# A second neighbour sum whose one-hot matrices are widened by ScalarE instead of being compared out by VectorE

## The chip, the core and the metric

One Trainium2 chip, one of its cores. The metric is the device time of one execution in microseconds (us), the median of several runs. The kernel is one program that computes a whole graph network with four blocks; the change touches one stage of it.

## The reference, cut to what matters

The graph has 3125 nodes of 256 features and 53125 directed edges. Four blocks follow one another, each on `relu(layernorm(x))` and each added back to `x`. The stage at hand is the second block's sum:

```python
def _L1_gnn_ref(x, edge_index, W, b):
    h = x @ W
    ...
    norm = dinv[row] * dinv[col]
    msg = h[row] * norm[:, None]
    out = jax.ops.segment_sum(msg, col, num_segments=n)
    return jax.nn.relu(out + b)
```

The same stage prepares something for the fourth block, the code of every edge's attributes:

```python
enc = jax.nn.relu(edge_attr @ edge_W.T + edge_b).reshape(-1, H, D)
```

## The kernel before, in words

The edges are sorted by destination and cut into 464 tiles of 128 (`NT`), each inside one block of 128 destination nodes. Four tiles are a group, so 116 groups. Before this stage the scaled features `h` have been written to `rows` in DRAM, one row of 256 floats per node.

`gather_sum` (stage name `L1s`) goes through the groups with five engines, each running its own list and waiting on semaphores:

- **GpSimd (POOL)** issues, per tile, an indirect DMA that gathers 128 rows of 1 KB into `L1s_rows` (line 1284). Eight groups of buffers form a ring; before a group it waits until the sums of the group eight before it are done.
- **VectorE (DVE)** makes a group's one-hot matrices in `mark` (line 1294): it compares the numbers 0 to 127 with the local destination of every edge, 128x512 at once, into one of three buffers `L1s_hot`. It adds each pair of tiles' sums from PSUM to the target (`add`, line 1304) and takes each pair's edge codes out of PSUM (`shift`, line 1310). `mark(n + 3)` stands at the end of group n.
- **TensorE (PE)** multiplies the one-hots with the gathered rows (`total`, line 1352) and, between these, a block of edge fields with the wide encoding matrix (`encoded`, line 1341).
- **SyncE (SP)** loads edge fields (line 1371) and stores each group's codes to `code_rows`, 512 KB a group (line 1378). Its DMAs leave in the order of its list; a wait at the head holds all behind it.
- **ScalarE (ACT)** has no work in this stage.

At the start of the stage VectorE makes three groups of one-hots, then `place` in three small steps, then the wide matrix: `wide[:, t, :] = encode * place[:, t]` for 32 values of t, in one instruction of 128x8192 (line 1321), then a memset of the target (line 1323). TensorE waits for the whole wide matrix before its first instruction.

An earlier stage (`L0s`) has already written the one-hots of all tiles as bytes to `hot_rows` in DRAM, where the later attention stages (`L2a`, `L3a`) read them back, 256 KB for four groups (line 1473), and widen them to float with ScalarE (line 1715).

Of the kernel before, what the change touches and what calls it, by code (L numbers as in the profile page):

```python
# [6 lines left out]
U8 = mybir.dt.uint8  # L7
ALU = mybir.AluOpType
ACT = mybir.ActivationFunctionType
AX = mybir.AxisListType  # L10

P = 128
# [3 lines left out]
D = 256  # L16
# [14 lines left out]
NT = 2 * NPR  # L31
U = 5
WT = 16
WP, WQ, WG = WT // 2, WT // 4, NT // WT
RQ = 10
CH = NT // 4
FT = P // 4
# [6 lines left out]
def wait(eng, sem, value):  # L44

    if isinstance(value, int) and value <= 0:
        return
    eng.wait_ge(sem, value)  # L50
    if not isinstance(value, int):
        eng.nop(nofuse=True)


def at(tensor, index):

    if isinstance(index, int):
        return tensor[:, index, :]
    return tensor[:, bass.ds(index, 1), :].rearrange("p a b -> p (a b)")


def spread(ap, axis, count):

    shape = list(ap.shape)
    shape.insert(axis, count)
    return ap.unsqueeze(axis).broadcast_to(shape)


def load_blocks(nc, engine, c, first, count):

    _, blocks = nc.values_load_multi_w_load_instructions(
        c.block_i[0:1, bass.ds(first + GP, count)], engines=[engine], min_val=0, max_val=NB - 1,
        skip_runtime_bounds_check_because="the table of blocks holds none above NB - 1")
    return blocks
# [1183 lines left out]
def gather_sum(nc, c, name, table, target, encode, offset):  # L1258

    ring, hots_held, held = 8, 3, 3
    with Stage(nc, name) as st:
        rows = [st.sb(f"rows{s}", [P, 4, D]) for s in range(ring)]
        hot = [st.sb(f"hot{s}", [P, 4, P]) for s in range(hots_held)]
        sums = [st.ps(f"sums{s}", [P, 512]) for s in range(held)]
        fields = [st.sb(f"fields{s}", [P, P]) for s in range(2)]
        wide, place = st.sb("wide", [P, FT, D]), st.sb("place", [P, FT])
        spread_out = st.sem("spread_out")
        code = [st.sb(f"code{s}", [P, 4, D]) for s in range(2)]  # L1270
        code_ps = [st.ps(f"code_ps{s}", [P, 2, D]) for s in range(2)]
        landed = [st.sem(f"landed{s}") for s in range(ring)]
        hot_ready, sums_ready, added, cleared, coded, code_ready = (
            st.sem(x) for x in ("hot_ready", "sums_ready", "added", "cleared", "coded", "code_ready"))
        code_stored, fields_landed = ([st.sem(f"{x}{s}") for s in range(2)] for x in ("code_stored", "fields"))
        block = st.block()

        @block.gpsimd
        def _(pool):
            for n in range(NT // 4):  # L1280
                wait(pool, sums_ready, 2 * (n - ring + 1))
                for u in range(4):
                    t = 4 * n + u
                    pool.indirect_dma_start(rows[n % ring][:, u, :], None, table,  # L1284
                                            bass.IndirectOffsetOnAxis(ap=c.index[:, t:t + 1], axis=0)
                                            ).then_inc(landed[n % ring], 16)
            for s in range(ring):
                pool.wait_ge(landed[s], 64 * len(range(s, NT // 4, ring)))

        @block.vector  # L1290
        def _(dve):
            def mark(n):
                wait(dve, sums_ready, 2 * (n - hots_held + 1))
                dve.tensor_tensor(hot[n % hots_held][:, :, :], spread(c.count[:, :], 1, 4),
                                  spread(c.local[:, 4 * n:4 * n + 4], 2, P), ALU.is_equal).then_inc(hot_ready, 1)

            def add(j, b):
                wait(dve, sums_ready, j + 1)
                if j:
                    wait(dve, added, j)  # L1300
                else:
                    wait(dve, cleared, 1)
                to = at(target, b)[:, 0:D]
                dve.tensor_tensor(to, to, sums[j % held][:, 0:D], ALU.add).then_inc(added, 1)

            def shift(j):
                wait(dve, coded, j + 1)
                if j % 2 == 0 and j >= 4:
                    wait(dve, code_stored[j // 2 % 2], 16 * (j // 4))
                dve.scalar_tensor_tensor(code[j // 2 % 2][:, j % 2 * 2:j % 2 * 2 + 2, :], code_ps[j % 2][:, :, :],  # L1310
                                         0.0, spread(offset, 1, 2), ALU.max, ALU.add).then_inc(code_ready, 1)

            for n in range(hots_held):
                mark(n)
            dve.tensor_tensor(place[:, :], c.ident[:, 0:FT], c.ident[:, FT:2 * FT], ALU.add).then_inc(spread_out, 1)
            dve.wait_ge(spread_out, 1)
            dve.tensor_tensor(place[:, :], place[:, :], c.ident[:, 2 * FT:3 * FT], ALU.add).then_inc(spread_out, 1)
            dve.wait_ge(spread_out, 2)
            dve.tensor_tensor(place[:, :], place[:, :], c.ident[:, 3 * FT:4 * FT], ALU.add).then_inc(spread_out, 1)
            dve.wait_ge(spread_out, 3)  # L1320
            dve.tensor_tensor(wide[:, :, :], spread(encode, 1, FT), spread(place[:, :], 2, D), ALU.mult
                              ).then_inc(spread_out, 1)
            dve.memset(target[:, :, :], 0.0).then_inc(cleared, 1)
            for n in range(NT // 4):
                if n % 4 == 0:
                    blocks = load_blocks(nc, mybir.EngineType.DVE, c, 2 * n, 8)
                shift(2 * n)
                add(2 * n, blocks[2 * n % 8])
                shift(2 * n + 1)
                add(2 * n + 1, blocks[2 * n % 8 + 1])  # L1330
                if n + hots_held < NT // 4:
                    mark(n + hots_held)

        @block.tensor
        def _(pe):
            def encoded(j):
                if j < NT // 2:
                    g = 2 * j // FT
                    wait(pe, fields_landed[g % 2], 64 * (g // 2 + 1))
                    wait(pe, code_ready, j - 1)  # L1340
                    pe.matmul(code_ps[j % 2][:, :, :].rearrange("p k d -> p (k d)"), fields[g % 2][:, :],
                              wide[:, 2 * j % FT:2 * j % FT + 2, :].rearrange("p t d -> p (t d)"), start=True, stop=True
                              ).then_inc(coded, 1)

            def total(j):
                n = j // 2
                wait(pe, hot_ready, n + 1)
                wait(pe, landed[n % ring], 64 * (n // ring + 1))
                wait(pe, added, j - held + 1)
                for k in range(2):  # L1350
                    u = j % 2 * 2 + k
                    last = pe.matmul(sums[j % held][:, 0:D], hot[n % hots_held][:, u, :], rows[n % ring][:, u, :],  # L1352
                                     start=k == 0, stop=k == 1)
                last.then_inc(sums_ready, 1)

            pe.wait_ge(spread_out, 4)
            encoded(0)
            for n in range(NT // 4):
                encoded(2 * n + 1)
                total(2 * n)  # L1360
                encoded(2 * n + 2)
                total(2 * n + 1)

        @block.sync
        def _(sp):
            def load_fields(g):
                own = slice(g * FT, min((g + 1) * FT, NT))
                if g * FT < NT:
                    wait(sp, coded, (g - 1) * FT // 2)
                    for f in range(4):  # L1370
                        sp.dma_start(fields[g % 2][f * FT:f * FT + own.stop - own.start, :], c.field_rows[f, own, :]
                                     ).then_inc(fields_landed[g % 2], 16)

            load_fields(0)
            load_fields(1)
            for n in range(NT // 4):
                sp.wait_ge(code_ready, 2 * n + 2)
                sp.dma_start(c.code_rows[:, 4 * n:4 * n + 4, :], code[n % 2][:, :, :]).then_inc(code_stored[n % 2], 16)
                if n % (FT // 4) == FT // 4 - 1:
                    load_fields(n // (FT // 4) + 2)  # L1380
            for s in range(2):
                sp.wait_ge(code_stored[s], 16 * (NT // 8))
# [1714 lines left out]
```

## Time and profile before

| what | us |
|---|---|
| median of 3 runs (5543.01 to 5557.91) | 5550.05 |
| profiled execution, its own time | 5545.85 |
| its span from first to last instruction | 5544.2 |
| stage `L1s`, from its first to its last instruction | 1222.3 to 1830.4 |
| busy over the whole span: PE, PEld, DVE, ACT, POOL | 4197.0, 3343.1, 3813.0, 1625.0, 3340.8 |

PE is TensorE's matmuls and PEld its weight loads; POOL's busy time here is the issuing of indirect DMAs. The granted clock is the share of TensorE's full 2.4 GHz. An entry "idle before" names what ended the time in which an engine did nothing; "issue" stands for nothing that the profile shows. A busy share over the whole span mixes stages with different limits, so the rows below come from this stage alone unless they say otherwise.

### The profile page before, as it was taken

To read this page: it belongs to the slowest core of one execution; us is meant where nothing else is said; L and a number is where in the kernel's file an instruction comes from. 1 tells how busy PE (TensorE), PEld (TensorE's weight loads), DVE (VectorE), ACT (ScalarE), POOL (GpSimd) and SP (SyncE) were. 2 spreads that over 40 slices of the span, in tenths; PEclk is the share of its full clock that TensorE was granted. 3 is DMA by queue.
4 is the path that set the end of the run, shared out by engine and by line. 5 is a ranking of instruction groups with operands and counts; after the bars stand their busy time and mean duration, and the time that the engine had idled before them with its cause. 6 is when DMAs were issued, how large, how long until landed. Compare 5 with 4: busy or idle time off the path is not lost. (4 is left out here: it accounts for less than half of the span.)

```text
span 5544.2 us, 68390 instructions
## 1 busy us (share of the span) xinstructions
PE 4197.0 (76%) x19108; PEld 3343.1 (60%) x19108; DVE 3813.0 (69%) x8691; ACT 1625.0 (29%) x3882; POOL 3340.8 (60%) x3108
## 2 busy tenths in 40 slices
PE   4666656367777678887987888799788888868886
PEld 4544445354444566666886666688666667756665
DVE  6644444275555569998536999853599996679998
ACT  3433333230000332222343222234322223522221
POOL 2388888717777467775136777513677760067775
PEclk9888888789999889998998999899899989989998
DMA  4488788736666477886027788612677862077775
GB/s 159 101 123 122 121 123 124 109 115 209 207 205 208 161 240 242 241 245 194 27 78 222 238 244 241 189 47 78 211 240 243 240 192 71 18 220 236 233 240 167
DMA packets 508432, 959.72 MB, mean 173 GB/s; under 512 B 85845, under 2 KB 298019, under 8 KB 507250
## 3 DMA queue, kind: packets, MB, share of 16 engines
q0 software_dynamic: 224512, 549.90, 39.5%
q1 hardware_dynamic: 283426, 404.92, 22.8%
q8 instruction: 168, 2.75, 0.2%
q14 instruction: 198, 1.62, 0.1%
q10 hardware_dynamic: 128, 0.52, 0.0%
HBM read 718.56 MB, written 236.50 MB: 172 GB/s over the span
## 5 line engine op out<-in xcount | busy, mean ns | idle before, releaser
L1458 POOL DMA_INDIRECT L2a_rows<-kv_rows,typed_index x960 | 953.6, 993 | 292.5 <-issue 292.5
L1763 PE MATMUL L2a_sums<-L2a_weighted,L2a_hot 128*128 128x264 f32 x2784 | 806.1, 437 | 199.0 <-DVE L2a_weighted L1613 175.0
L866 POOL DMA_INDIRECT sum_rows<-L0s_rows,L0s_row_of x464 | 730.7, 1575 | 153.1 <-issue 119.5
L1763 PEld LDWEIGHTS L2a_sums<-L2a_weighted,L2a_hot 128*128 128x128 f32 x2784 | 566.6, 213 | 342.8 <-DVE L2a_weighted L1613 199.0
L1752 PE MATMUL L2a_query<-x,L2a_turned 128*128 x2784 | 711.2, 406 | 60.3 <-ACT L2a_turned L1707 34.2
L1752 PEld LDWEIGHTS L2a_query<-x,L2a_turned 128*128 128x128 f32 x2784 | 572.5, 207 | 174.1 <-issue 80.3
L1284 POOL DMA_INDIRECT L1s_rows<-rows,index x464 | 460.1, 992 | 270.4 <-issue 133.5
L1458 POOL DMA_INDIRECT L3a_rows<-feature_rows,index x464 | 482.0, 1039 | 154.4 <-issue 154.1
L1001 PE MATMUL L0s_message<-features,L0s_share 128*128 x928 | 311.7, 495 | 304.4 <-ACT L0s_share L966 304.4
L1458 POOL DMA_INDIRECT hold<-kv_rows,typed_index x432 | 426.7, 988 | 178.0 <-issue 178.0
L2288 POOL TENSOR_SCALAR L2d_here<-hold,mask 128x256 f32<-128x256 f32 x200 | 183.1, 934 | 540.8 <-DVE hold L2364 392.8
L1715 ACT ACTIVATE L2a_hot<-L2a_hot 128x512 f32<-128x512 uint8 x348 | 218.8, 630 | 820.4 <-PE L2a_sums L1763 820.4
L1001 PEld LDWEIGHTS L0s_message<-features,L0s_share 128*128 128x128 f32 x928 | 216.7, 244 | 383.7 <-issue 347.3
L1517 DVE TENSOR_REDUCE L2a_score<-L2a_prods 128x32 f32<-128x1024 f32 x348 | 416.8, 1198 | 0.4
L900 DVE TENSOR_TENSOR L0s_hot<-count,early 128x512 f32<-128x512 f32 x116 | 80.7, 696 | 425.7 <-ACT L0s_hot L979 421.7
L1511 DVE TENSOR_TENSOR L2a_prods<-L2a_query,L2a_rows 128x1024 f32<-128x1024 f32 x240 | 291.6, 1215 | 111.7 <-DMA L2a_rows<-kv_rows,typed_index 99.1
L1352 PE MATMUL L1s_sums<-L1s_rows,L1s_hot 128*128 128x256 f32 x928 | 264.7, 411 | 123.0 <-issue 100.6
L1352 PEld LDWEIGHTS L1s_sums<-L1s_rows,L1s_hot 128*128 128x128 f32 x928 | 182.5, 205 | 287.5 <-issue 227.7
L1707 ACT ACTIVATE L2a_turned<-L2a_turn 128x512 f32<-128x512 uint8 x348 | 218.8, 630 | 441.8 <-PE L2a_query L1752 416.0
L1763 PE MATMUL L3a_sums<-L3a_weighted,L3a_hot 128*128 128x264 f32 x928 | 271.8, 440 | 65.6 <-DVE L3a_weighted L1613 58.1
L1542 DVE TENSOR_TENSOR acc<-acc,L2a_sums 128x264 f32 x696 | 286.1, 411 | 10.6 <-PE L2a_sums L1763 10.4
L1613 DVE TENSOR_TENSOR L2a_weighted<-L2a_rows,L2a_weighted 128x1024 f32<-128x1024 f32 x240 | 290.2, 1209 | 0.0
(421 smaller groups left out, 8285.4 us busy)
## 6 DMA issues: line engine op xcount, KB each, us to landing
code_rows<-L1s_code SPq DMA_DIRECT2D x116, 512.0 KB, 3.2
L3a_code<-code_rows SPq DMA_DIRECT2D x116, 512.0 KB, 4.2
L0s_wide<-source_rows SPq DMA_DIRECT2D x116, 256.0 KB, 4.0
L2a_turn<-turned_rows SPq DMA_DIRECT2D x87, 256.0 KB, 4.4
L2a_pens<-mask_rows SPq DMA_DIRECT2D x87, 256.0 KB
L2a_hot<-hot_rows SPq DMA_DIRECT2D x87, 256.0 KB, 3.7
kv_rows<-L2d_key_rows SPq DMA_DIRECT2D x50, 384.0 KB, 2.6
kv_rows<-L2d_value_rows SPq DMA_DIRECT2D x150, 128.0 KB, 2.4
```

The costliest lines, as they stand in the source:

```text
L866: pool.indirect_dma_start(c.sum_rows[u], bass.IndirectOffsetOnAxis(ap=row_of[:, 4 * n + u:4 * n + u + 1], axis=0), rows[n % ring][:, u, :] ...
L1001: last = pe.matmul(message[n % 2][:, u, :], share[n % 2][:, u, :], at(c.q, b[i])[:, 0:D], start=True, stop=True)
L1284: pool.indirect_dma_start(rows[n % ring][:, u, :], None, table, bass.IndirectOffsetOnAxis(ap=c.index[:, t:t + 1], axis=0)).then_inc(landed ...
L1352: last = pe.matmul(sums[j % held][:, 0:D], hot[n % hots_held][:, u, :], rows[n % ring][:, u, :], start=k == 0, stop=k == 1)
L1458: pool.indirect_dma_start(rows[n % ring][:, u, :], None, table, bass.IndirectOffsetOnAxis(ap=index_of[:, t:t + 1], axis=0)).then_inc(lande ...
L1511: dve.tensor_tensor(prods[q % 2][:, :, :], query[q % 2][:, :, :], other, ALU.mult).then_inc(multiplied, 1)
L1517: last = dve.tensor_reduce(own.rearrange("p k h -> p (k h)"), prods[q % 2][:, :, :].rearrange("p k (h d) -> p (k h) d", h=H), AX.X, ALU.add)
L1542: dve.tensor_tensor(at(c.acc, b), at(c.acc, b), sums[(m * WP + j) % held][:, :], ALU.add).then_inc(added, 1)
L1613: dve.tensor_tensor(weighted[:, 4 * q:4 * q + 4, :].rearrange("p k (h d) -> p k h d", h=H)[:, :, :, 0:HD], rows[quad % ring][:, :, values: ...
L1707: act.activation(turned[quad % 2][:, :, :].rearrange("p u e -> p (u e)"), turn8[n % 2][:, q * 4 * P:(q + 1) * 4 * P], ACT.Copy).then_inc(t ...
L1752: last = pe.matmul(query[q % 2][:, u, :], turned[quad % 2][:, u, :], at(c.q, b[2 * q + u // 2]), start=True, stop=True)
L1763: last = pe.matmul(sums[(m * WP + j) % held][:, :], hot[quad % 2][:, j % 2 * 2 + k, :], weighted[:, 2 * j + k, :], start=k == 0, stop=k == 1)
```

## The change

VectorE makes neither the one-hots nor the wide matrix any more. SyncE loads the bytes of `hot_rows` into two new buffers `hot8`, four groups at a time (29 loads of 256 KB, two at the start and 27 in the loop); ScalarE widens each group's 128x512 to float, and makes the wide matrix in 32 copies of 128x256, each scaled by a column of `place`. TensorE waits per pair of tiles for as many of the copies as it needs, instead of for all at the start.

```diff
+        hot8 = [st.sb(f"hot8_{s}", [P, WT * P], U8) for s in range(2)]
...
-            def mark(n):
-                wait(dve, sums_ready, 2 * (n - hots_held + 1))
-                dve.tensor_tensor(hot[n % hots_held][:, :, :], spread(c.count[:, :], 1, 4),
-                                  spread(c.local[:, 4 * n:4 * n + 4], 2, P), ALU.is_equal).then_inc(hot_ready, 1)
...
-            for n in range(hots_held):
-                mark(n)
             dve.tensor_tensor(place[:, :], c.ident[:, 0:FT], c.ident[:, FT:2 * FT], ALU.add).then_inc(spread_out, 1)
...
-            dve.wait_ge(spread_out, 3)
-            dve.tensor_tensor(wide[:, :, :], spread(encode, 1, FT), spread(place[:, :], 2, D), ALU.mult
-                              ).then_inc(spread_out, 1)
             dve.memset(target[:, :, :], 0.0).then_inc(cleared, 1)
...
-                if n + hots_held < NT // 4:
-                    mark(n + hots_held)
+
+        @block.scalar
+        def _(act):
+            def widen(n):
+                if n < NT // 4:
+                    g, q = n // WQ, n % WQ
+                    wait(act, hot_landed[g % 2], 16 * (g // 2 + 1))
+                    wait(act, sums_ready, 2 * (n - hots_held + 1))
+                    act.activation(hot[n % hots_held][:, :, :].rearrange("p u e -> p (u e)"),
+                                   hot8[g % 2][:, q * 4 * P:(q + 1) * 4 * P], ACT.Copy).then_inc(hot_ready, 1)
+
+            act.wait_ge(spread_out, 3)
+            for t in range(FT):
+                act.activation(wide[:, t, :], encode, ACT.Copy, scale=place[:, t:t + 1]).then_inc(widened, 1)
+                if t % 8 == 3 and t // 8 < hots_held:
+                    widen(t // 8)
+            for n in range(hots_held, NT // 4):
+                widen(n)
...
+                    wait(pe, widened, min(2 * j + 2, FT))
...
-            pe.wait_ge(spread_out, 4)
...
+            def load_hot(g):
+                if g < WG:
+                    wait(sp, hot_ready, (g - 1) * WQ)
+                    sp.dma_start(hot8[g % 2][:, :], c.hot_rows[:, g * WT * P:(g + 1) * WT * P]).then_inc(hot_landed[g % 2], 16)
+
             load_fields(0)
+            load_hot(0)
+            load_hot(1)
             load_fields(1)
             for n in range(NT // 4):
+                if n and n % WQ == 0:
+                    load_hot(n // WQ + 1)
                 sp.wait_ge(code_ready, 2 * n + 2)
```

**VectorE at the start of the stage and in its first group.** Before (`L1s_hot` is a group's one-hots, `L1s_wide` the wide matrix, `acc` the target):

```order
L1294 TENSOR_TENSOR L1s_hot<-count,early 128x512 x3
L1315 TENSOR_TENSOR L1s_place<-ident 128x32
L1317 TENSOR_TENSOR L1s_place<-L1s_place,ident 128x32
L1319 TENSOR_TENSOR L1s_place<-L1s_place,ident 128x32
L1321 TENSOR_TENSOR L1s_wide<-L_encode,L1s_place 128x8192
L1323 MEMSET acc 128x6600
L71 TENSOR_LOAD block_i
L1310 SCALAR_TENSOR_TENSOR L1s_code<-L1s_code_ps,L_offset 128x512
L1304 ISA
L1304 TENSOR_TENSOR acc<-acc,L1s_sums 128x256
...
L1294 TENSOR_TENSOR L1s_hot<-count,early 128x512
```

Now:

```order
L1310 TENSOR_TENSOR L1s_place<-ident 128x32
L1312 TENSOR_TENSOR L1s_place<-L1s_place,ident 128x32
L1314 TENSOR_TENSOR L1s_place<-L1s_place,ident 128x32
L1315 MEMSET acc 128x6600
L71 TENSOR_LOAD block_i
L1307 SCALAR_TENSOR_TENSOR L1s_code<-L1s_code_ps,L_offset 128x512
L1301 ISA
L1301 TENSOR_TENSOR acc<-acc,L1s_sums 128x256
```

The 116 comparisons and the one wide product are gone; the memset and the first group follow `place` directly.

**ScalarE in this stage**, where it had no row before; now (`L1s_hot_0` and `L1s_hot_1` on the right of an arrow are the byte buffers):

```order
L1336 ACTIVATE L1s_wide<-L_encode,L1s_place 128x256 x4
L1331 ACTIVATE L1s_hot<-L1s_hot_0 128x512
L1336 ACTIVATE L1s_wide<-L_encode,L1s_place 128x256 x8
L1331 ACTIVATE L1s_hot<-L1s_hot_0 128x512
L1336 ACTIVATE L1s_wide<-L_encode,L1s_place 128x256 x8
L1331 ACTIVATE L1s_hot<-L1s_hot_0 128x512
L1336 ACTIVATE L1s_wide<-L_encode,L1s_place 128x256 x12
L1331 ACTIVATE L1s_hot<-L1s_hot_0 128x512
L1331 ACTIVATE L1s_hot<-L1s_hot_1 128x512 x4
```

The first three groups' one-hots stand after 4, 12 and 20 of the 32 copies; from the fourth group on only widenings follow, four from each byte buffer in turn.

**SyncE's queue** from the start of the stage, as a piece of the difference (- before, + now):

```order
-L1371 DMA L1s_fields<-field_rows 32x128 x8
-L1378 DMA code_rows<-L1s_code 128x1024 x8
-L1371 DMA L1s_fields<-field_rows 32x128 x4
...
+L1379 DMA L1s_fields<-field_rows 32x128 x4
+L1385 DMA L1s_hot_0<-hot_rows 128x2048
+L1385 DMA L1s_hot_1<-hot_rows 128x2048
+L1379 DMA L1s_fields<-field_rows 32x128 x4
+L1395 DMA code_rows<-L1s_code 128x1024 x4
+L1385 DMA L1s_hot_0<-hot_rows 128x2048
```

The loads of bytes stand between the field loads at the start, and then one after every fourth store of codes.

## Rows read from the trace of the kernel before

**Rows 1.** Busy time in a stretch of 100 us inside the stage.

```profile
core 0: us, PE busy (x) PEld busy (x) DVE busy (x) ACT busy (x) POOL busy (x), PEclk, DMA share, GB/s
1300.00:1400.00 100.00, 77.67 (x242) 45.52 (x240) 53.81 (x101) 0.00 (x0) 76.24 (x79) 0.97 0.64 207
```

**Rows 2.** Groups of instructions, 1195 to 1860 us: line engine op, count, busy, mean ns, idle before.

```profile
L1284 POOL DMA_INDIRECT L1s_rows<-rows,index x464 | 460.1, 992 | 270.4 <-issue 133.5 <-ACTq L87 129.3 <-PE L1s_sums L1352 7.7
...
L1352 PEld LDWEIGHTS L1s_sums<-L1s_rows,L1s_hot 128*128 128x128 f32 x928 | 182.5, 205 | 287.5 <-issue 227.7 <-DVE L1s_hot L1294 44.9
...
L1294 DVE TENSOR_TENSOR L1s_hot<-count,early 128x512 f32<-128x512 f32 x116 | 79.3, 685 | 9.7 <-PEq L87 9.7
```

**Rows 3.** Waits of POOL, 1222 to 1831 us: total, times, longest.

```profile
POOL L1s_rows L1284 <- issue: 133.5, 438, 0.3
...
POOL L1s_rows L1284 <- PE L1s_sums L1352: 7.7, 25, 0.3
```

**Rows 4.** The tile of gathered rows: ns min/median/max, first and last start.

```profile
L1284 POOL DMA_INDIRECT L1s_rows<-rows,index x464: 942/946/8257, 1223.1 to 1823.4; - x155
...
DMA to landing us min/median/max: 2.6/3.1/10.0
```

**Rows 5.** Timeline of POOL at the start: start, us, idle before.

```profile
1223.14 1.35 POOL L1284 DMA_INDIRECT L1s_rows<-rows,index  x1 [129.30 <-ACTq L87]
1224.79 0.98 POOL L1284 DMA_INDIRECT L1s_rows<-rows,index  x1 [0.30 <-issue]
1226.07 8.26 POOL L1284 DMA_INDIRECT L1s_rows<-rows,index  x1 [0.30 <-issue]
...
1235.89 0.95 POOL L1284 DMA_INDIRECT L1s_rows<-rows,index  x1 [0.30 <-issue]
```

**Rows 6.** Timeline of DVE over the same start.

```profile
1222.30 1.90 DVE L1294 TENSOR_TENSOR L1s_hot<-count,early 128x512 f32<-128x512 f32 x3 [9.73 <-PEq L87]
...
1224.78 8.73 DVE L1321 TENSOR_TENSOR L1s_wide<-L_encode,L1s_place 128x8192 f32<-128x8192 f32 x1
1234.83 5.56 DVE L1323 MEMSET acc<- 128x6600 f32 x1 [1.32 <-issue]
```

**Rows 7.** Timeline of all engines, 1530 us.

```profile
1530.07 0.68 DVE L1294 TENSOR_TENSOR L1s_hot<-count,early 128x512 f32<-128x512 f32 x1
...
1530.28 1.29 POOL L1284 DMA_INDIRECT L1s_rows<-rows,index  x1 [0.30 <-issue]
```

**Rows 8.** Timeline of all engines, 1510 us: POOL beside `shift`.

```profile
1510.63 0.69 DVE L1310 SCALAR_TENSOR_TENSOR L1s_code<-L1s_code_ps,L_offset 128x512 f32<-128x512 f32 x1
...
1511.04 0.95 POOL L1284 DMA_INDIRECT L1s_rows<-rows,index  x1 [0.30 <-issue]
```

**Rows 9.** Timeline of a later attention stage, 3223 us.

```profile
3223.94 0.63 ACT L1715 ACTIVATE L2a_hot<-L2a_hot 128x512 f32<-128x512 uint8 x1 [1.15 <-PE L2a_sums L1763]
3224.16 0.95 POOL L1458 DMA_INDIRECT hold<-kv_rows,typed_index  x1 [0.31 <-issue]
```

**Rows 10.** Tile of the last attention stage's one-hots, and ScalarE's 128x256 in other stages.

```profile
L1715 ACT ACTIVATE L3a_hot<-L3a_hot x116: 612/630/631, 4896.6 to 5516.8; 128x512 f32<-128x512 uint8 x116
...
DMA to landing us min/median/max: 2.9/3.7/10.2
...
L1189 ACT ACTIVATE hold<-x,L0m_shift,L0m_gap x25: 586/604/640, 1133.4 to 1207.5; 128x256 f32<-128x256 f32 x25
```

**Rows 11.** Timeline of PE around 1525 us.

```profile
1525.13 2.05 PE L1352 MATMUL L1s_sums<-L1s_rows,L1s_hot 128*128 128x256 f32 x4 [2.54 <-issue]
...
1528.56 1.03 PE L1352 MATMUL L1s_sums<-L1s_rows,L1s_hot 128*128 128x256 f32 x4
```

**Rows 12.** Timeline of the start and of the end of the stage.

```profile
1222.25 3.58 SPq L1371 DMA_DIRECT2D L1s_fields<-field_rows  x8
...
1237.46 1.51 PE L1352 MATMUL L1s_sums<-L1s_rows,L1s_hot 128*128 128x256 f32 x4
...
1830.01 0.42 DVE L1304 TENSOR_TENSOR acc<-acc,L1s_sums 128x256 f32 x1 [0.31 <-PE L1s_sums L1352]
```

More of the change, by code:

```diff
@@ L1268, in gather_sum @@
         wide, place = st.sb("wide", [P, FT, D]), st.sb("place", [P, FT])
-        spread_out = st.sem("spread_out")
+        hot8 = [st.sb(f"hot8_{s}", [P, WT * P], U8) for s in range(2)]
+        spread_out, widened = st.sem("spread_out"), st.sem("widened")
         code = [st.sb(f"code{s}", [P, 4, D]) for s in range(2)]
@@ L1274, in gather_sum @@
             st.sem(x) for x in ("hot_ready", "sums_ready", "added", "cleared", "coded", "code_ready"))
-        code_stored, fields_landed = ([st.sem(f"{x}{s}") for s in range(2)] for x in ("code_stored", "fields"))
+        code_stored, fields_landed, hot_landed = (
+            [st.sem(f"{x}{s}") for s in range(2)] for x in ("code_stored", "fields", "hot_landed"))
         block = st.block()
```

## The prediction

> **What bounds the kernel now.** I read the busy times by stretches first, then the groups of the stage, the waits of its engines, and last the timeline of the two engines that meet. Inside the stage no engine is full: TensorE is busy 77.67 of 100 us, GpSimd 76.24, VectorE 53.81, ScalarE none [rows 1]. Busy time alone would name TensorE. The waits do not. TensorE's weight loads stood idle 227.7 us for nothing that the profile names, beside 44.9 put down to VectorE's one-hots [rows 2]. As the one-hots are three groups ahead, I read both as waits for gathered rows that had not landed. GpSimd never waits: before its gathers it stands idle 133.5 + 7.7 us in 438 + 25 gaps, the longest 0.3 us, so 0.305 us each, its own pause between two issues [rows 3]. Its 464 gathers take 460.1 us [rows 2], and 460.1 + 141.2 = 601.3 us is the whole way from the first at 1223.1 to the end of the last, 1823.4 + 0.95 [rows 4]. **The stage is a chain of 464 issues on GpSimd**, and the engines behind it follow: the last addition is over at 1830.43 [rows 12], 6.0 us after the last issue.
>
> So what changes the length of an issue changes the stage. Their median is 0.946 us, their mean 0.992 and the longest 8.257 [rows 2, 4]. If all took the median they would need 464 x 0.946 = 438.9 us; **the excess is 460.1 - 438.9 = 21.2 us.**
>
> Where does the excess lie? The longest issue began at 1226.07 and ended at 1234.33 [rows 5]; VectorE's wide product ran from 1224.78 to 1233.51 [rows 6], so the issue ended 0.82 us after it. The same pattern in small: an issue that began at 1530.28 took 1.29 us and ended at 1531.57, 0.82 us after the end of a `mark` at 1530.75 [rows 7]. An issue that needs 0.95 us thus seems to be held some 0.13 us after its start until VectorE is done. The wide product cost 8.26 - 0.95 = 7.3 us; the other 21.2 - 7.3 = 13.9 us are 0.12 us for each of the 116 `mark`s [rows 2], of which some meet the start of an issue and others don't. It is not every VectorE instruction: an issue beside `shift` (PSUM read, 1510.63 to 1511.32) took 0.95 us [rows 8], one inside the 5.56 us memset 0.95 [rows 5, 6]. The two that hold it are those with two inputs in SBUF.
>
> A rule of the Trainium skill speaks against this reading. SBUF — State Buffer, section "Who interferes with whom", says that a tensor_tensor has no mode that takes both port pairs and that a probe saw it not stall DMAs issued by GpSimd; by that alone the change would gain nothing here. The same section says that a VectorE instruction with two SBUF inputs does contend with a GpSimd instruction that reads SBUF. The 8.26 us issue decides for the second, at least for an indirect gather, which reads its indices from SBUF.
>
> **The change, part by part.**
>
> *Wide product off VectorE.* Removed: 8.73 us at the start. GpSimd's third issue falls from 8.26 to 0.95: -7.3 us on the path. What waits today for the wide matrix, TensorE's first matmul, isn't late: its first sum comes at 1237.46 [rows 12], after the fourth issue, which today starts only behind the held one, at 1234.33 + 0.30.
>
> *The `mark`s off VectorE.* 79.3 us of VectorE's time [rows 2], of which nothing counts as such; their hold of GpSimd does: -13.9 us.
>
> *32 copies and 116 widenings on ScalarE.* A widening of the same shape takes 0.630 us elsewhere; a 128x256 instruction takes 0.604 [rows 10]. One group needs 0.63 of the 5.06 us between groups (79 / 4 groups in 100 us [rows 1]). At the start the copies need at most 32 x 0.604 = 19.3 us, or 2.4 us for a group's four, half of what GpSimd needs for a group (4 x 1.251 = 5.0). The first widening waits for its bytes: queued behind four field loads (half of 3.58 us from 1222.25 [rows 12]) and landed 3.7 us later [rows 10], so about 1227.8; the first group's fourth gather is issued at 1223.14 + 3 x 1.251 = 1226.9 and lands 3.1 us later [rows 4], at 1230. ScalarE's start is hidden by GpSimd's first four issues; without that cover it would be the 4.7 us from 1223.1 to 1227.8, once. Does ScalarE hold GpSimd as VectorE did? In a later stage a widening at 3223.94 to 3224.57 covers the start of an issue at 3224.16, which took 0.95 [rows 9]: no, so 0. The other end is the price of the `mark`s: 13.9 / 79.3 = 0.175 us per busy us, and with 116 x 0.63 + 32 x 0.604 = 92.4 us of ScalarE that is +16.2. I take 0, the row of the same kind of instruction.
>
> *29 loads of 256 KB.* 7.6 MB over some 580 us are 13 GB/s beside 207, with the DMA engines busy 0.64 [rows 1]: nothing on the path while rows and bytes wait in buffers. On SyncE each load costs an issue in front of a code store. The wait that it adds there, for the widening of the group just finished, was met several groups earlier, since that widening goes out when the sums three groups before are done; nothing queues behind it.
>
> *The extra wait of TensorE, the 116 fewer instructions between VectorE's `shift`s.* TensorE needs 77.67 us for 19.75 groups, 3.9 us a group of 5.06, and GpSimd may run eight groups ahead. Nothing on the path; if this cover were gone, see the second rival.
>
> *The sum.* -7.3 - 13.9 + 0 = **-21.2 us**, 5545.85 - 21.2 = 5524.7 for the profiled execution. That one lies 4.2 us below the median of the runs; from the median the sum gives 5550.05 - 21.2 = 5528.9. I forecast **5528**. What is late next is again GpSimd: 464 x (0.946 + 0.305) = 580.5 us. A difference of about 0.3%, 16.7 us, is what a measurement of this kernel can tell from no change.
>
> **The rivals.**
>
> *Something else keeps the pace of the `mark`s (0.13).* The start gains its 7.3 us, but the 5.06 us between groups stay, because the landing of gathers or TensorE is as slow. Speaking for it: TensorE falls to half its clock (1.2 of 2.4 GHz) after a wait: four matmuls took 2.05 us after 2.54 idle, 1.03 a little later [rows 11]. Against it: 0.97 was granted over the stretch, TensorE waits for rows, GpSimd never waits. 5550.05 - 7.3 = 5542.8, from the profiled execution 5538.6.
>
> *ScalarE holds GpSimd too (0.05).* The 16.2 us come back: -21.2 + 16.2 = -5.0, about 5545. Against it stands the row at 3224 us.
>
> *The one-hots come late (0.05): slower.* The place is SyncE's queue: the load for groups 4g + 4 to 4g + 7 leaves only after the code store of group 4g - 1, so about four groups, 4 x 5.0 = 20 us, less 0.63 for the widening, before TensorE needs it. It decides from a landing time of 19.4 us on. Past that, each of the 27 loads in the loop adds its lateness: at 21.5 us 27 x 2.1 = 57, net +36, 5586. The loads of the same bytes in the other stages land in 3.7 us, at most 10.2 [rows 10], half of what it takes.
>
> *The change does not take effect where it should (0.02).* Were the excess GpSimd's own irregularity and not VectorE's hold, the issues would keep it: 5550. The two ends at 0.82 us speak against that.
>
> **How the numbers follow.** The forecast has 0.75. Its own range is the sum set on the lowest and highest of the runs, 5543.01 - 21.2 = 5521.8 to 5557.91 - 21.2 = 5536.7, and some 7 us below it, since a median of other runs may lie as far off as those runs do from theirs. Above, the range reaches to the first rival's 5542. **5515 to 5542**; left out are the late one-hots, the unchanged cases and the tails. Faster by over 0.3% means below 5533.4. The forecast lies only 5 us inside that, so of its 0.75 I give 0.06 to "within"; the first rival's 0.13 falls with it, as do the second and the last; some of the first rival, where part of the pace is gained, is faster. **Faster 0.70, same 0.25, slower 0.05.**
>
> **What would show it.** Right: issues of gathers with a mean near 0.946 us, none of several us, and a stage of about 587 instead of 608 us; the first sum near 1231; ScalarE busy some 85 to 92 us in the stage. Wrong: gaps on GpSimd above 0.305 us (then TensorE has become the bound), issues over 1 us beside widenings, or TensorE idle before sums with ScalarE's one-hots named in steps of four groups (then SyncE's queue is late).

## The result, and the profile after

The changed kernel takes 5531.31 us (median of 6 runs, 5527.44 to 5535.57) against 5553.01 (6 runs, 5543.01 to 5557.91): 21.7 us less, a ratio of 0.9967 with a 95% interval of 0.9956 to 0.9977. On another chip it was 5524.6 against 5546.33, 0.9960 (0.9947 to 0.9974). The forecast was 5528, in a range of 5515 to 5542, from a gain of 21.2.

The first view is the groups of instructions from 1195 to 1860 us of the changed kernel (line, engine, operation, count, busy us, mean ns, idle before and what ended it):

```profile
L1286 POOL DMA_INDIRECT L1s_rows<-rows,index x464 | 439.7, 948 | 270.2 <-issue 263.2 <-PE L1s_sums L1361 7.0
...
L1361 PEld LDWEIGHTS L1s_sums<-L1s_rows,L1s_hot 128*128 128x128 f32 x928 | 181.3, 203 | 283.9 <-issue 224.7 <-ACT L1s_hot L1331 44.4
...
L1331 ACT ACTIVATE L1s_hot<-L1s_hot 128x512 f32<-128x512 uint8 x116 | 72.9, 629 | 487.3 <-PE L1s_sums L1361 484.9 <-DMA L1s_hot<-hot_rows 2.3
...
L1336 ACT ACTIVATE L1s_wide<-L_encode,L1s_place 128x256 f32<-128x256 f32 x32 | 13.1, 492 | 12.3 <-DVE L1s_place L1314 12.3
```

The issues take 439.7 us where they took 460.1 [rows 2], 20.4 us less. TensorE's weight loads still stand idle for nothing that the view names (224.7 us, 227.7 before); I read this as waiting for rows, and the run with half the gathers below bears it out. The view puts 44.4 us down to the one-hots, now ScalarE's, where it put 44.9 down to VectorE's, which speaks against a wait for whoever makes them. The tile of gathered rows (ns min/median/max, first and last start) has lost its long issue; the longest was 8257 ns [rows 4]:

```profile
L1286 POOL DMA_INDIRECT L1s_rows<-rows,index x464: 942/947/1019, 1219.2 to 1799.1; - x155
```

The timeline of GpSimd at the start, its first and its fifth issue: five issues are over after 6.1 us, where before the third alone ended 11.2 us after the first began [rows 5]:

```profile
1219.19 1.02 POOL L1286 DMA_INDIRECT L1s_rows<-rows,index  x1 [129.11 <-issue]
...
1224.31 0.94 POOL L1286 DMA_INDIRECT L1s_rows<-rows,index  x1 [0.30 <-issue]
```

The same stretch as in [rows 1] shows VectorE relieved (42.12 us busy, 53.81 before), TensorE no busier (76.10, 77.67 before, at nearly the same clock), and more issues and bytes (81 and 228 GB/s, 79 and 207 before):

```profile
1300.00:1400.00 100.00, 76.10 (x242) 44.83 (x240) 42.12 (x82) 13.22 (x21) 75.62 (x81) 0.98 0.70 228
```

Below, the length of a stage is taken on VectorE between its two records of line 87, where one stage closes and the next opens: 607.9 us before, 585.9 after, 22.0 less. The two profiled executions differ by less, 5545.85 - 5535.09 = 10.8 us. Of the three first attention stages, whose code is untouched, two were longer in the profile after: 636.1, 631.8, 635.1 us against 628.1, 631.9, 628.1. The runs tell whether that belongs to the change (see the last section).

### The profile page after: what moved, and what is told of

It reads as the page before. It is cut to its first block and busy times, and to the rows that moved or that the text cites. A ratio compares the mean times of both kernels' runs of the same rounds, so it can differ in the third digit from the quotient of the medians.

```text
span 5533.4 us, 68558 instructions
## 1 busy us (share of the span) xinstructions
PE 4187.6 (76%) x19108; PEld 3338.2 (60%) x19108; DVE 3734.1 (67%) x8574; ACT 1712.8 (31%) x4030; POOL 3333.6 (60%) x3108
## 5 line engine op out<-in xcount | busy, mean ns | idle before, releaser
L1475 POOL DMA_INDIRECT L2a_rows<-kv_rows,typed_index x960 | 963.8, 1004 | 292.6 <-issue 292.6
L1286 POOL DMA_INDIRECT L1s_rows<-rows,index x464 | 439.7, 948 | 270.2 <-issue 263.2
L1475 POOL DMA_INDIRECT L3a_rows<-feature_rows,index x464 | 482.0, 1039 | 154.7 <-issue 154.7
L1361 PEld LDWEIGHTS L1s_sums<-L1s_rows,L1s_hot 128*128 128x128 f32 x928 | 181.3, 203 | 283.9 <-issue 224.7
L1301 DVE TENSOR_TENSOR acc<-acc,L1s_sums 128x256 f32 x232 | 97.6, 421 | 309.0 <-PE L1s_sums L1361 308.8
L960 ACT ACTIVATE L0s_rows<-L0s_message 128x512 f32<-128x512 f32 x232 | 138.3, 598 | 504.1 <-DMA sum_rows<-L0s_rows,L0s_row_of 493.7
```

## The experiments

The theory: an issue on GpSimd is held until a VectorE instruction with two SBUF inputs is done, and the sum of the issues, with the pauses between them, sets the length of the stage. The rivals: the gain is only TensorE's earlier start, or the wait for VectorE's one-hots. Each run below is one profiled execution unless intervals are given; all differences are to the changed kernel.

| run | sum of the issues, us | longest, us | stage, us |
|---|---|---|---|
| before | 460.1 | 8.257 | 607.9 |
| after | 439.7 | 1.019 | 585.9 |
| one-hots back on VectorE | 450.5 | 1.462 | 597.4 |
| wide matrix back on VectorE | 447.2 | 9.417 | 593.3 |
| extra comparison, to SBUF | 454.0 | 1.465 | 601.8 |
| extra comparison, to PSUM | 451.2 | 1.467 | 597.4 |
| extra tensor_scalar, one SBUF input | 441.7 | 1.182 | 587.9 |
| bytes loaded late | 438.9 | 1.019 | 607.0 |
| half the gathers (232) | 219.3 | 1.022 | 433.9 |

**One part undone: the one-hots on VectorE again.**

```diff
+            def mark(n):
+                wait(dve, sums_ready, 2 * (n - hots_held + 1))
+                dve.tensor_tensor(hot[n % hots_held][:, :, :], spread(c.count[:, :], 1, 4),
+                                  spread(c.local[:, 4 * n:4 * n + 4], 2, P), ALU.is_equal).then_inc(hot_ready, 1)
...
-                if t % 8 == 3 and t // 8 < hots_held:
-                    widen(t // 8)
-            for n in range(hots_held, NT // 4):
-                widen(n)
```

> The one-hots are made by VectorE again, the wide matrix stays with ScalarE; no byte loads. Theory (an issue on GpSimd is held until a VectorE instruction with two SBUF inputs ends): the stage takes 585.9 + 13.9 = 599.8 us, the 464 issues 439.7 + 13.9 = 453.6 us, none above 1.7 us. Rival (the gain is the earlier start of TensorE alone, whose first sum came at 1225.9 instead of 1237.5): the stage stays at 586 us and the issues at 440.

```profile
L1286 POOL DMA_INDIRECT L1s_rows<-rows,index x464: 942/946/1462, 1214.0 to 1804.6; - x155
```

The stage came to 597.4 us, 11.5 more, the issues to 450.5, 10.8 more. The direction and the place are the theory's; 3 us of the expected 13.9 are missing, as it depends on which comparisons meet the start of an issue: here 47 issues were held beside a comparison, in the trace before 58.

**The other part undone: the wide matrix on VectorE again.**

```diff
-            for t in range(FT):
-                act.activation(wide[:, t, :], encode, ACT.Copy, scale=place[:, t:t + 1]).then_inc(widened, 1)
...
+            dve.wait_ge(spread_out, 3)
+            dve.tensor_tensor(wide[:, :, :], spread(encode, 1, FT), spread(place[:, :], 2, D), ALU.mult
+                              ).then_inc(widened, 1)
```

> The wide matrix is one VectorE product again, the one-hots stay with ScalarE. Theory: one issue of about 8.3 us, all others near 0.946, the issues 439.7 + 7.3 = 447.0 us, the stage 585.9 + 7.3 = 593.2 us. Rival (the start alone, by TensorE): the stage comes back to 608 us, as TensorE again waits for the whole wide matrix.

The timelines of GpSimd and VectorE at the start of that run:

```profile
1217.59 9.42 POOL L1286 DMA_INDIRECT L1s_rows<-rows,index  x1 [130.09 <-issue]
1227.31 0.98 POOL L1286 DMA_INDIRECT L1s_rows<-rows,index  x1 [0.30 <-issue]
...
1217.42 8.69 DVE L1316 TENSOR_TENSOR L1s_wide<-L_encode,L1s_place 128x8192 f32<-128x8192 f32 x1
1227.44 5.56 DVE L1318 MEMSET acc<- 128x6600 f32 x1 [1.32 <-issue]
```

One issue held, now the first, ending 0.90 us after the product; the others beside the memset are 0.95 to 0.98. The stage took 593.3 us, 7.4 more, not the 608 of the rival, though TensorE waited for the whole wide matrix again. The two parts make 10.8 + 7.5 = 18.3 us of issues, together they were 20.4.

**The work without the wait: the comparison added to the changed kernel**, into a tile that nobody reads, once written to SBUF, once to PSUM.

```diff
+        junk = st.sb("junk", [P, 4, P])
...
                 add(2 * n + 1, blocks[2 * n % 8 + 1])
+                dve.tensor_tensor(junk[:, :, :], spread(c.count[:, :], 1, 4), spread(c.local[:, 4 * n:4 * n + 4], 2, P),
+                                  ALU.is_equal)
```

The second has `st.ps` in place of `st.sb`.

> The changed kernel with one more VectorE instruction in each group, the comparison of before into a tile that nobody reads (two SBUF inputs, written to SBUF). Theory: the issues rise by about 13.9 us to 453 and the stage by the same to 600 us, though nothing waits for the added work. Rival (it was the waiting for VectorE's one-hots that cost time, not the hold): no change, 586 us.

> As the run with the added comparison, but its result goes to PSUM. Theory (two SBUF inputs are what holds an issue, whatever is written): the issues near 453 us and the stage near 600, scaled by the time that the instruction takes. Rival (the write to SBUF holds it, or the reading and writing together): issues 440, stage 586 us.

The issues in the run that writes to PSUM:

```profile
L1287 POOL DMA_INDIRECT L1s_rows<-rows,index x464: 942/949/1467, 1221.8 to 1813.3; - x155
```

With SBUF the stage took 601.8 us (15.9 more, the issues 14.3 more), with PSUM 597.4 (11.5 and 11.5). Nothing waits for the added work, so it isn't the waiting for one-hots. With PSUM nothing is written to SBUF and the issues are held all the same: reading two SBUF inputs is enough.

**One SBUF input: a tensor_scalar added** in the same place.

```diff
+                dve.tensor_scalar(junk[:, :], wide[:, 0:2, :].rearrange("p t d -> p (t d)"), 2.0, None, ALU.mult)
```

> The changed kernel with one more VectorE instruction in each group, a tensor_scalar of 128x512 with one SBUF input, written to SBUF into a tile that nobody reads. Theory (two SBUF inputs hold an issue): issues 440 us, stage 586 us. Rival (the Trainium skill, SBUF - State Buffer, Who interferes with whom: a tensor_scalar can enter a mode that takes both port pairs): some issues held, each until the instruction's end, in all up to 14 us if it takes as long as the comparison, less if it is shorter.

A piece of the timeline of that run:

```profile
1324.38 0.42 DVE L1324 TENSOR_SCALAR L1s_junk<-L1s_wide 128x512 f32<-128x512 f32 x1
1324.47 1.15 POOL L1287 DMA_INDIRECT L1s_rows<-rows,index  x1 [0.30 <-issue]
```

The issues rose by 2.0 us only, but this one took 1.15 and ended 0.82 us after the tensor_scalar, like those beside a comparison. Of the issues that began beside a tensor_scalar 17 took 1.0 us or more, and each ended 0.81 to 0.82 us after it. The instruction takes 0.42 us for 128x512 where the comparison takes 0.68, so it is the faster one; in which mode it ran no row tells. So two inputs are not the only way to hold an issue; the theory as I put it is too narrow, and the rival, the Trainium skill's rule on modes that take both port pairs (SBUF — State Buffer, "Who interferes with whom"), agrees with the row. Why the memset holds nothing these runs do not show.

**The bytes later**, the mechanism of the prediction's slower rival.

```diff
-                if n and n % WQ == 0:
-                    load_hot(n // WQ + 1)
+                if n >= 2 * WQ and n % WQ == 0:
+                    load_hot(n // WQ)
```

> The changed kernel with the 27 loads of bytes in the loop issued four groups later, just before their group. By the price of the prediction's slower rival each load's lateness is added: 20 us less lead leaves -0.6 us, with a landing of 3.7 that is 4.3 us late, 27 x 4.3 = 116 us, stage 702 us. By the other account, that TensorE needs 3.9 of 5.0 us a group and catches up 4.4 us in four groups while GpSimd runs up to eight groups ahead, nothing or a few us are lost: stage 586 to 592 us, no wait on GpSimd above 0.31.

The timeline of ScalarE and TensorE around one load:

```profile
1608.91 1.67 ACT L1331 ACTIVATE L1s_hot<-L1s_hot 128x512 f32<-128x512 uint8 x3 [15.44 <-DMA L1s_hot<-hot_rows]
...
1609.60 2.08 PE L1361 MATMUL L1s_sums<-L1s_rows,L1s_hot 128*128 128x256 f32 x4 [5.66 <-ACT L1s_hot L1331]
1611.46 1.61 PE L1350 MATMUL L1s_code_ps<-L1s_wide,L1s_fields 128*128 128x512 f32 x2
1612.91 1.03 PE L1361 MATMUL L1s_sums<-L1s_rows,L1s_hot 128*128 128x256 f32 x4
```

Both accounts missed: the stage took 607.0 us, 21.1 more. TensorE loses 5.66 us here and some 1.6 more at half its clock (granted 0.50 from 1609.5 to 1611.4 us, 1.00 from 1613), and there are 26 such waits in all; but then it works without a pause, 1.72 us for a pair where GpSimd delivers one in 2.5, and wins most of it back. GpSimd lost nothing (438.9 us of issues, no pause above 0.32): the ring of eight groups took the lag up, and the whole loss stands at the end, between GpSimd's last issue and the last sum, 26.5 us instead of 4.6.

**Half the gathers**: what is late next. Two of each group's four gathers are left out, and both pairs of tiles are summed from the rows of the first, so the sums are not the reference's.

```diff
-                for u in range(4):
+                for u in range(2):
...
-                    last = pe.matmul(sums[j % held][:, 0:D], hot[n % hots_held][:, u, :], rows[n % ring][:, u, :],
+                    last = pe.matmul(sums[j % held][:, 0:D], hot[n % hots_held][:, u, :], rows[n % ring][:, k, :],
```

> The changed kernel with two of each group's four gathers left out; both pairs of tiles are summed from the rows of the first. It shows what is late next. GpSimd needs 232 x 1.251 = 290 us. If TensorE is next: 3.9 us a group or a little less at full clock, 116 x 3.9 = 452, stage 440 to 470 us, with GpSimd waiting for the sums. If the pace had been the landing of rows or the DMA engines: near 300 to 400. If VectorE or the code stores: the gap in TensorE's timeline names them.

The groups of GpSimd and a stretch of 100 us in that run:

```profile
L1286 POOL DMA_INDIRECT L1s_rows<-rows,index x232 | 219.3, 945 | 318.1 <-issue 170.0 <-PE L1s_sums L1361 148.1
...
1300.00:1400.00 100.00, 96.61 (x332) 61.82 (x331) 56.85 (x110) 16.99 (x27) 51.96 (x55) 1.00 0.70 236
```

The stage took 433.9 us. Now GpSimd waits 148.1 us for the sums, TensorE is busy 96.61 of 100 us at its full clock: TensorE is next, at some 3.7 us a group, a little less than I had expected.

**The cure carried to the attention stages.** Their weighting (`weigh`, 128x1024, 1.21 us) has two SBUF inputs too, and their issues average 1004 ns (`L2a`) and 1039 (`L3a`). In the first attempt ScalarE writes the probabilities a second time, into PSUM, and VectorE reads them there; the sums must give up one of three banks for it. Its control only gives up the bank.

```diff
-    held, codes = 3, 4
+    held, codes = 2, 4
...
-                    weighted[:, 4 * q:4 * q + 4, HD::HC].unsqueeze(3).broadcast_to([P, 4, H, HD]), ALU.mult
+                    prob_ps.rearrange("p (u h) -> p u h", h=H)[:, 4 * q:4 * q + 4, :].unsqueeze(3).broadcast_to([P, 4, H, HD]),
+                    ALU.mult
...
+                    act.activation(prob_ps, below_ps, ACT.Exp).then_inc(prob_copied, 1)
```

> The changed kernel with the same cure in the four attention stages: ScalarE writes the probabilities a second time, into a PSUM bank of their own (the sums keep two banks instead of three), and VectorE's weighting multiplies SBUF rows with PSUM probabilities, one SBUF input instead of two. In the changed kernel the issues of these stages take 963.8 + 432.0 us for 1392 and 482.0 for 464; at 0.947 us they would need 1318 and 439, so 120 us of holds. Theory: the issues come to about 0.95 us each, and the stages lose up to 120 us, less where VectorE, busy 566 of 636 us, becomes the bound: 5410 to 5490. Rival (two banks for the sums stall TensorE, or VectorE sets the pace already): issues at 0.95 us but the stages as long as before, 5531 or more.

> The changed kernel with two banks for the sums of the attention stages instead of three, and nothing else; the control to the run with the probabilities in PSUM, whose attention stages took 643.5, 643.4, 640.4 and 661.7 us against 636.1, 631.8, 635.1 and 647.3 in the changed kernel. If the missing bank costs that run its gain: stages of 650 to 680 us, longer than with the probabilities in PSUM, so that the shorter issues were worth the difference. If the bank costs nothing: 628 to 647 us as in the changed kernel, and it is the second exponential or the reading of PSUM that made the stages longer.

The groups of GpSimd's attention issues in the changed kernel, in the control with two banks, and in the run with the probabilities in PSUM, with a wait of GpSimd in the first attention stage of the last:

```profile
L1475 POOL DMA_INDIRECT L2a_rows<-kv_rows,typed_index x960 | 963.8, 1004 | 292.6 <-issue 292.6
```

```profile
L1475 POOL DMA_INDIRECT L2a_rows<-kv_rows,typed_index x960 | 961.4, 1001 | 292.5 <-issue 292.2 <-DVE L2a_weighted L1630 0.3
```

```profile
L1476 POOL DMA_INDIRECT L2a_rows<-kv_rows,typed_index x960 | 909.4, 947 | 332.1 <-issue 264.8
...
POOL L2a_rows L1476 <- DVE L2a_weighted L1632: 23.8, 32, 1.4
```

The holds are gone, 947 ns an issue and none of the `L2a` stages over 1.04 us, though the weighting still takes 1.21: one input in SBUF and one in PSUM holds nothing. Yet the kernel is slower: 5581.91 us against 5548.06 before, a ratio of 1.0068 (1.0054 to 1.0081). GpSimd now waits for the weighting, which it did not do. The control, with the holds left as they are (961.4 us for the same 960 issues), took 5572.97 against 5546.13, 1.0049 (1.0032 to 1.0066), its attention stages 638.5, 640.2, 640.8 and 651.9 us. That lies between the two outcomes that I had expected of it: the first three are above the 628.1 to 636.5 us that they take with three banks, and short of 650. In the control GpSimd waits as little as before, and its way from the first issue of a stage to the end of the last takes 605 us in each of the first three stages, in the changed kernel 603 to 608; what grew is the time from the last issue to the end of the stage, 32 to 35 us where it had been some 27. So with two banks the engines behind GpSimd fall behind, and shorter issues run into them: with the probabilities in PSUM the stages took 643.5, 643.4, 640.4 and 661.7 us, the third as long as the control's and the others 3 to 10 us longer. Whether the second exponential or the reading of PSUM adds these was not separated. What the cure would be worth with three banks stays open; it wasn't tried, as the stage uses all eight.

**The hold made shorter**: the weighting in two halves, beside the changed kernel on the same chip.

```diff
-                dve.tensor_tensor(
-                    weighted[:, 4 * q:4 * q + 4, :].rearrange("p k (h d) -> p k h d", h=H)[:, :, :, 0:HD],
...
+                for k in range(0, 4, 2):
+                    own = slice(4 * q + k, 4 * q + k + 2)
+                    last = dve.tensor_tensor(
+                        weighted[:, own, :].rearrange("p k (h d) -> p k h d", h=H)[:, :, :, 0:HD],
...
+                last.then_inc(weighted_ready, 1)
```

> The changed kernel with the attention stages' weighting (two SBUF inputs, 1.20 us, 464 of them) cut into two instructions of half the size. An issue on GpSimd that is held till the end of an instruction waits at most as long as that instruction. If the halves let it in between: issues of these stages fall from 964 + 432 us for 1392 and 482 for 464 by about half of the 120 us of holds, and the stages by up to 60 us in all, 5470 to 5500. Against it: VectorE gains some 0.14 us an instruction, 16 us a stage; if it or TensorE is as close to the bound as GpSimd, the stages stay at 628 to 647 us or grow, 5531 or more; and if two instructions back to back hold an issue as one does, the issues stay.

> The changed kernel itself beside it on the same chip: 5521 to 5537 us, the stage 586 us, issues 439 to 440 us; the attention stages each 628 to 637 and 647 us, with the issues of the stage plus 141 us plus some 27 us making up each of the first three.

The issues and the weighting of the last attention stage (ns min/median/max), first in the changed kernel beside it on the same chip, then with the halves:

```profile
L1475 POOL DMA_INDIRECT L3a_rows<-feature_rows,index x464: 942/946/1958, 4858.8 to 5476.9; - x155
L1630 DVE TENSOR_TENSOR L3a_weighted<-L3a_rows,L3a_weighted x116: 1203/1210/1269, 4895.9 to 5496.0; 128x1024 f32<-128x1024 f32 x116
```

```profile
L1475 POOL DMA_INDIRECT L3a_rows<-feature_rows,index x464: 942/946/1432, 4845.3 to 5448.8; - x155
L1632 DVE TENSOR_TENSOR L3a_weighted<-L3a_rows,L3a_weighted x232: 668/678/702, 4882.0 to 5468.7; 128x512 f32<-128x512 f32 x116
```

5509.09 us against 5524.6 for the changed kernel and 5546.33 before: 0.9932 of before (0.9919 to 0.9946), 15.5 us better than the change. VectorE works longer (2 x 0.678 for 1.21 us), yet the longest issue fell from 1958 to 1432 ns and this stage from 644.2 to 629.8 us, its issues from 478.0 to 463.4. The `L2a` stages hardly moved (632.5, 631.4, 631.4 to 629.3, 630.9, 631.9). There as many issues took over 1.0 us (319 with the halves, 312 without), but 306 of them over 1.05 us where it had been 111: the long holds became shorter and the short ones longer. Why is not shown. In all the issues of these stages fell by 19.9 us, a third of the 60 that I had put as possible, and the kernel's time by 15.5, a quarter; the 5470 to 5500 us were missed. Of the versions tried this is the fastest.

## Why the prediction was right

- **The bound.** A chain of 464 issues on GpSimd, each with 0.305 us after it: shown. Added VectorE work that nobody waits for lengthens the issues and the stage with them (14.3 and 15.9 us; 11.5 and 11.5), while the pauses between issues stay at 141 us in all of these runs; late one-hots don't slow GpSimd at all.
- **The excess of 21.2 us.** Measured 439.7 us of issues against the 438.9 forecast, 20.4 less than before; in the four later runs with this stage unchanged they took 438.8 or 438.9. The stage took 585.9 us instead of 607.9. Of its 22.0 us 1.4 lie behind the last issue, 4.6 us to the last sum instead of 6.0, which the prediction had at nothing. For the profiled execution the sum gave 5524.7 us and 5535.09 came; the last section has what made up the difference.
- **The wide product, -7.3.** Shown by putting it back alone: +7.5 us of issues. The prediction passes over one of its own rows: the issue at 1224.79 [rows 5] began 0.01 us after the product and took 0.98 us, though the product ran on for 8.7. What it says of a hold holds only for issues that begin later (see the last section).
- **The `mark`s, -13.9.** The mechanism is shown, the size varies: 10.8 us put back alone, 14.3 as added work. In the trace before, the issues that began beside a comparison carry 14.1 us over 0.946 each, 58 of them were held, and those beside `shift`, `add`, the memset or no VectorE instruction carry nothing. The term is a matter of phase between two engines, not a constant per instruction.
- **"Those with two inputs in SBUF".** Right for the two instructions of this change, and reading is enough; too narrow as a rule, since a tensor_scalar with one input held an issue in the same way.
- **ScalarE holds nothing, 0 of 16.2.** Right: with 116 widenings and 32 copies the longest issue is 1019 ns. It was busy 72.9 + 13.1 = 86.0 us, in the forecast 85 to 92; a copy took 0.492 us where I had taken 0.604 from an instruction with two operands per partition.
- **Loads and queues, nothing.** Right: ScalarE waited 2.3 us for bytes, once, at the start. The first sum came 6.7 us after the first issue, forecast 7.9; that it stands at 1225.9 and not near 1231 is also since the stage began 4 us earlier in this execution.
- **The slower rival** had the right place and a wrong price. I let each load's lateness add up; the late bytes cost 21.1 us and not 116, as TensorE needs less than GpSimd for a group and catches up. So the forecast stood even safer from this rival than its price said.
- **The first rival**, that TensorE takes over the pace, did not come: with half the gathers TensorE does a group in 3.7 us, against the 5.0 that GpSimd needs.

## What to carry to other kernels

When a gather issued by GpSimd sets the pace, look at the longest of its issues and at what VectorE does in just these: in these runs an instruction with two SBUF inputs held an issue that began within it until its end, whoever waited for its result. Give such work to ScalarE, or try cutting it into shorter instructions, which helped in one of two kinds of stage here. Before a cure is carried to another stage, check that what it takes there, a PSUM bank in this case, isn't what holds that stage's other engines up.

## What the runs showed of the hardware that I had not expected

An issue that is held ends 0.81 to 0.90 us after the VectorE instruction, whether that is a product of 8.73 us, a comparison of 0.68 or a tensor_scalar of 0.42; a memset of 5.56 us holds nothing. Who begins first decides: in all traces of this stage with comparisons the issues that began before a comparison, or up to 0.037 us after its start, took their 0.95 us, and those that began later (from 0.039 us on) were held, unless less than some 0.13 us of the instruction was left. The other way round, an issue can hold VectorE: in the run with one SBUF input 16 of the 116 added tensor_scalars, each begun 0.52 to 0.75 us after an issue, took 0.45 to 0.675 us instead of 0.42, all ending 1.19 us after that issue began.

So an instruction of length L exposes L - 0.17 us to the issues, one every 1.251 us. An estimate from this, if no phase is preferred: (L - 0.17)^2 / 2 / 1.251 us each, 12 us for 116 comparisons and 3 us for 116 tensor_scalars. The issues beside them carried 11.4 to 14.2 us and 2.6 us. Shorter instructions thus cost less than in proportion; the `L2a` stages, where weightings of 1.21 us meet the issues in another phase, stay far below the estimate (150 us by it, 61 to 75 us carried).

The scatter of this kernel's runs, some 15 us, seems to come from the same hold. In ten profiles whose attention code is the same, the issues of each of the three `L2a` stages sum to between 458.9 and 467.2 us, and the length of the stage follows them, 628.1 to 636.5 us, with a correlation of 0.94 over the 30 stages; the pauses between issues were 141 us in each. This is the larger part of why the two profiled executions differ by only 10.8 us and the medians by 21.7: in the one after, two of the three stages had 467.2 and 466.1 us of issues, in the one before 458.9 and 459.3. The changed kernel's second profile has 463.4, 463.1 and 462.2, so nothing ties the longer stages to the change. What sets the phase in a given run was not tried.
